# Two-best expert stage: 24 tiles scattered into blocks by expert, 8 tiles multiplied by all experts

**Profile.** How to read it: one execution, slowest core, us unless ns; L and a number is a source line. 1 busy time by engine, 2 the same in 40 slices (tenths; PEclk the granted TensorE clock), 3 DMA queues, 4 the chain that set the end, 5 groups by cost and what they waited for, 6 DMA issues and landing times. The chain is left out here.

```text
span 3142.2 us, 65700 instructions
## 1 busy us (share of the span) xinstructions
PE 2992.7 (95%) x26994; PEld 2217.1 (71%) x27010; DVE 2173.6 (69%) x6079; ACT 1122.2 (36%) x1963; POOL 892.9 (28%) x921
## 2 busy tenths in 40 slices
PE   8998999999899978888999999999999979998999
PEld 6776766666577755667888888888888866776444
DVE  5666356111476689566999989999899984666666
ACT  5654211122466678443222222222222214554000
POOL 1322000233232322002444544445444451332000
PEclk9999999999999999999999999999999989999999
DMA  4011210243410000411000000000000011010000
GB/s 139 29 43 30 61 66 21 76 120 93 120 42 29 16 11 1 148 50 56 4 5 6 5 5 5 5 6 5 5 5 5 6 31 55 29 42 2 14 21 21
DMA packets 79242, 112.36 MB, mean 36 GB/s; under 512 B 11872, under 2 KB 62304, under 8 KB 78560
## 3 DMA queue, kind: packets, MB, share of 16 engines
q1 hardware_dynamic: 71760, 98.58, 9.4%
q0 software_dynamic: 6144, 8.52, 1.4%
q10 hardware_dynamic: 1040, 1.05, 0.1%
HBM read 87.03 MB, written 21.10 MB: 34 GB/s over the span
## 5 line engine op out<-in xcount | busy, mean ns | idle before, releaser
L2213 POOL TENSOR_TENSOR pk_hisig<-pk_hihot,pk_sigs 128x512 f16<-128x512 f16 x512 | 520.8, 1044 | 664.2 <-DVE pk_hihot L2489 662.9
L2311 PE MATMUL pk_ps<-X,dw_downT 128*128 128x256 f32 x2048 | 480.3, 385 | 0.0
L2357 PE MATMUL pk_ps<-ew_up,pk_act_h 128*128 128x256 f32 x2048 | 461.2, 384 | 1.7 <-DVE pk_act_h L2477 1.7
L2357 PEld LDWEIGHTS pk_ps<-ew_up,pk_act_h 128*128 128x128 f32 x2048 | 390.3, 192 | 57.7 <-issue 2.0
L2311 PEld LDWEIGHTS pk_ps<-X,dw_downT 128*128 128x128 f32 x2048 | 380.9, 191 | 60.0 <-issue 14.8
L687 DVE TENSOR_REDUCE a_mx<-a_ps_s 128x8 f32<-128x1024 f32 x192 | 226.3, 1221 | 194.8 <-PE a_ps_s L515 171.2
L2221 ACT ACTIVATE pk_act_h<-pk_ps 128x512 f32<-128x512 f32 x256 | 152.9, 598 | 546.1 <-PE pk_ps L2311 546.1
L2490 DVE TENSOR_TENSOR pk_lohot<-pk_iota_h,pk_ps 128x1024 f16<-128x1024 f16 x256 | 310.7, 1214 | 0.0
L341 ACT ACTIVATE a_pT<-a_ps_s 128x512 f32<-128x512 f32 x384 | 198.0, 605 | 91.5 <-PE a_ps_s L532 91.5
L2691 PE MATMUL mo_ps<-mw_we,mo_xnT 128*128 128x512 f32 x512 | 224.7, 596 | 0.0
L2477 DVE TENSOR_TENSOR pk_act_h<-pk_act_h,pk_ps 128x512 f32<-128x512 f32 x256 | 171.7, 681 | 61.1 <-PE pk_ps L2341 61.1
(11 more groups left out here) (380 smaller groups left out, 5197.0 us busy)
## 6 DMA issues: line engine op xcount, KB each, us to landing
ro_w<-in_L_W SPq DMA_DIRECT2D x16, 1024.0 KB, 7.4
i_ctx_t<-in_ctxT SPq DMA_DIRECT2D x16, 512.0 KB, 4.0
i_side<-in_side SPq DMA_DIRECT2D x16, 512.0 KB, 4.8
row_dram<-sh_row SPq DMA_DIRECT2D x8, 512.0 KB, 3.0
sum_dram<-sh_new SPq DMA_DIRECT2D x8, 512.0 KB, 2.9
X<-sum_dram SPq DMA_DIRECT2D x4, 1024.0 KB, 9.2
wa_ctx_t<-in_ctxT SPq DMA_DIRECT2D x8, 512.0 KB, 4.1
dw_downT<-in_L_downT SPq DMA_DIRECT2D x1, 4096.0 KB, 14.8
```

What stands on the lines that cost most here:

```text
L2213: ins = pool.tensor_tensor(hisig[:, buf, n, :, :, :], hi, sig2.broadcast_to([P, TP, 2, ECH]), ALU.mult)
L2311: ins = pe.matmul(hid.bank(f"h{c}")[:, j * 2 * P:(j + 1) * 2 * P], downT[:, k, e * P:(e + 1) * P], XT[:, p, k, :], start=(k == 0), stop=(k ...
L2357: ins = pe.matmul(tail.bank("y")[:, 0:D], act_h[:, p % 2, c, s * P:(s + 1) * P], up[:, c, :], start=(c == 0), stop=(c == ECH - 1))
```

**Starting point.**

- time, median of 3: 3143.2 us
- profiled execution: 3143.96 us, span 3142.2 us
- TensorE busy in the span: 2992.7 us (95%)
- VectorE, ScalarE, GpSimd busy: 2173.6, 1122.2, 892.9 us
- DMA moved: 112.36 MB
- expert matmuls (`mo_ps<-mw_we,mo_xnT`): 224.7 us, 512 records, first at 2904.5 us
- first transposes of the stage: 2900.1 us

**Task.**

```python
        logits = xf @ gate_w.T
        w, sel = jax.lax.top_k(logits, TOP_K)          # TOP_K = 2 of 8
        w = jax.nn.softmax(w.astype(jnp.float32), axis=1).astype(xf.dtype)
        n = xf.shape[0]                                # 4096
        w_full = jnp.zeros((n, NUM_EXPERTS), dtype=xf.dtype)
        w_full = w_full.at[jnp.arange(n)[:, None], sel].add(w)
        expert_out = jnp.einsum('nc,edc->ned', xf, expert_w)   # expert_w: 8 x 256 x 256
        out = jnp.einsum('ne,ned->nd', w_full, expert_out)
    ...
    x = x + _L3_ffn_ref(_layernorm(x, axis=-1), L3_ffn_gate_w, L3_ffn_expert_w)
```

**Change tried.** Groups 6 and 7 (8 tiles) keep the old way, in which every expert multiplies every row. The other 24 tiles go in three chunks of eight tiles. For a chunk, the choices of all eight tiles are worked out at once. Two small matmuls (a strict triangle of ones, and all ones) with scans on VectorE give each row a position in a region ordered by expert, each expert's part rounded up to blocks of 128 rows. GpSimd writes each tile's normalised rows twice, by indirect DMA, to their positions in DRAM (16 transfers a chunk). The 24 blocks of a chunk (16 full ones' worth of rows and up to eight for rounding) are then taken in 12 pairs: loaded five pairs ahead, turned, multiplied each by the one expert that a table in SBUF names (TensorE loads that entry into a register), copied by ScalarE and stored to DRAM. At the end GpSimd gathers each row's two products, and VectorE adds them to `X` with their weights. All regions are filled with zeros by three transfers of the SyncE queue while the product-key stage finishes its first tiles. The normalisation moves to ScalarE. The loops over groups are unrolled in both kernels.

```diff
@@ -2187,9 +2189,15 @@
                     sp.wait_ge(x_stored[t // G], 16)
                 if t >= 2:
                     tail.wait_taken(sp, t - 2, "y")
+                if t >= 2 and t - 2 < len(blank):
+                    rows = blank[t - 2].rearrange("(p r) n -> p r n", p=P)
+                    sp.wait_ge(zero_ready, 1)
+                    sp.dma_start(rows, zero[:, :].rearrange("p (a n) -> p a n", a=1).broadcast_to(rows.shape)).then_inc(
+                        blanked, 16)
                 sp.dma_start(xo[:, t % 2, :], x_dram[:, t * D:(t + 1) * D]).then_inc(xo_loaded[t % 2], 16)
             hid.wait_full(sp, PAIRS - 1, f"h{UNITS - 1}")
             late.load(sp)
+            sp.wait_ge(blanked, 16 * len(blank))
 
         @block.gpsimd
         def _(pool):
...
+MOE_SENT = 6
+MOE_SIDE = 2
+MOE_CHUNKS = MOE_SENT // MOE_SIDE
+MOE_PAIRS = (2 * MOE_SIDE * G + MOE) // 2
+MOE_BLOCKS = 2 * MOE_PAIRS
+MOE_REGION = MOE_BLOCKS * P
+MOE_AHEAD = 5
+MOE_BATCH = MOE_SIDE * G
...
+            for c in range(MOE_CHUNKS):
+                pool.wait_ge(pos_ready, c + 1)
+                for i in range(MOE_BATCH):
+                    for n in range(2):
+                        pool.indirect_dma_start(
+                            out=sent[c][:, :], in_=xn[:, c * MOE_SIDE + i // G, i % G, :], in_offset=None,
+                            out_offset=bass.IndirectOffsetOnAxis(ap=pos_i[:, c, i, n:n + 1], axis=0)).then_inc(
+                                sent_done[c], 16)
+            for g in range(MOE_SENT):
+                c = g // MOE_SIDE
+                if g % MOE_SIDE == 0:
+                    for s in range(4):
+                        pool.wait_ge(kept[s], 16 * len([n for n in range((c + 1) * MOE_PAIRS) if n % 4 == s]))
+                if g >= 2:
+                    pool.wait_ge(sums_ready, g - 1)
+                for u in range(G):
+                    for n in range(2):
+                        at = (g % MOE_SIDE) * G + u
+                        pool.indirect_dma_start(
+                            out=got[:, g % 2, u, n, :], out_offset=None, in_=made[c][:, :],
+                            in_offset=bass.IndirectOffsetOnAxis(ap=pos_i[:, c, at, n:n + 1], axis=0)).then_inc(
+                                gathered[g % 2], 16)
+
...
+            def turned(n):
+                src = xt.arrived(act)
+                xt.take(act.activation(xbT[:, n % 2, :, :, :].rearrange("p h k n -> p (h k n)"), src[:, :], ACT.Copy))
+
+            def products(n):
+                src = ys.arrived(act)
+                if n >= 4:
+                    act.wait_ge(kept[n % 4], 16 * (n // 4))
+                ys.take(act.activation(yb[:, n % 4, :, :].rearrange("p h n -> p (h n)"), src[:, :], ACT.Copy))
+
+            layer_norm_scale(act, None, keep, rstd, rstd_sq, None)
+            act.wait_ge(nmr_ready, 1)
+            norm(0)
+            norm(1)
+            columns(0)
+            columns(1)
+            norm(6)
+            logits(0)
+            norm(7)
+            ratio(0)
+            columns(6)
...
+            for n in range(MOE_CHUNKS * MOE_PAIRS):
+                if n in (1, 2):
+                    columns(3 + n)
+                if n == 3:
+                    logits(2)
+                if n == 5:
+                    ratio(2)
+                if n + 1 < MOE_CHUNKS * MOE_PAIRS:
+                    turned(n + 1)
+                products(n)
+
...
+            def ranks(b):
+                if b == 0:
+                    pe.wait_ge(consts, 4)
+                pe.wait_ge(hot_ready, b + 1)
+                dst = small.empty(pe)
+                size = MOE * MOE_BATCH
+                moving = both[:, :, :].rearrange("p e i -> p (e i)")
+                pe.matmul(dst[:, 0:size], before[:, :], moving, start=True, stop=True)
+                small.filled(pe.matmul(dst[:, size:2 * size], ones[:, :], moving, start=True, stop=True))
+
...
+            def turned(n):
+                dst = xt.empty(pe)
+                pe.wait_ge(loaded[n % (MOE_AHEAD + 1)], 16 * (n // (MOE_AHEAD + 1) + 1))
+                for h in range(2):
+                    for k in range(KC):
+                        at = (h * KC + k) * P
+                        ins = pe.transpose(dst[:, at:at + P], xb[:, n % (MOE_AHEAD + 1), h, k * P:(k + 1) * P], ident[:, :])
+                turn_use[n] = xt.filled(ins)
+
+            def experts_of(n):
+                c, p = n // MOE_PAIRS, n % MOE_PAIRS
+                if p == 0:
+                    pe.wait_ge(table_ready, c + 1)
+                return [pe.value_load(table[0:1, c, j:j + 1], min_val=0, max_val=MOE - 1)
+                        for j in (2 * p, 2 * p + 1)]
+
+            def products(n, experts):
+                dst = ys.empty(pe)
+                xt.wait_taken(pe, turn_use[n])
+                for h in range(2):
+                    for k in range(KC):
+                        ins = pe.matmul(dst[:, h * D:(h + 1) * D], xbT[:, n % 2, h, k, :],
+                                        we[:, k, bass.ds(experts[h], 1), :].rearrange("p e n -> p (e n)"),
+                                        start=(k == 0), stop=(k == KC - 1))
+                ys.filled(ins)
+
+            columns(0)
+            columns(1)
+            logits(0)
+            turned_logits(0)
+            columns(6)
+            columns(7)
+            logits(dense)
+            ranks(0)
+            turned_logits(dense)
+            columns(2)
+            columns(3)
+            logits(1)
+            for u in range(G):
+                for q in range(MOE // 2):
+                    two_experts(6, u, q)
+                    if u == 0 and q == 0:
+                        turned_logits(1)
+                    if u == 1 and q == 3:
+                        ranks(1)
+            experts = experts_of(0)
+            turned(0)
+            for n in range(MOE_CHUNKS * MOE_PAIRS):
+                if n in (1, 2):
+                    columns(3 + n)
+                if n == 3:
+                    logits(2)
+                if n == 4:
+                    turned_logits(2)
+                if n == 8:
+                    ranks(2)
+                if n + 1 < MOE_CHUNKS * MOE_PAIRS:
+                    turned(n + 1)
+                products(n, experts)
+                if n + 1 < MOE_CHUNKS * MOE_PAIRS:
+                    experts = experts_of(n + 1)
+            for u in range(G):
+                for q in range(MOE // 2):
+                    two_experts(7, u, q)
+
...
+            def ranks(c):
+                src = small.arrived(dve)
+                size = MOE * MOE_BATCH
+                step(dve.tensor_copy(tot[:, :, :], src[:, size:2 * size].rearrange("p (e i) -> p e i", e=MOE)))
+                step(dve.tensor_tensor_scan(upto[:, :, :].rearrange("p e i -> p (e i)"),
+                                            carry[:, :, :].rearrange("p e i -> p (e i)"),
+                                            tot[:, :, :].rearrange("p e i -> p (e i)"), 0.0, ALU.mult, ALU.add))
+                dve.tensor_scalar(need[:, :], upto[:, :, MOE_BATCH - 1], float(P - 1), None, ALU.add)
+                step(dve.tensor_tensor(place[:, :, :], upto[:, :, :], tot[:, :, :], ALU.subtract))
+                n = small.take(dve.tensor_tensor(place[:, :, :], src[:, 0:size].rearrange("p (e i) -> p e i", e=MOE),
+                                                 place[:, :, :], ALU.add))
+                small.wait_taken(dve, n)
+
...
+            def positions(c):
+                step(dve.tensor_tensor(place[:, :, :], place[:, :, :], over_tiles(begin[:, :]), ALU.add))
+                for n in range(2):
+                    ins = dve.tensor_tensor(at_e[:, n, :, :], place[:, :, :], hot[:, n, :, :], ALU.mult)
+                step(ins)
+                for n in range(2):
+                    ins = dve.tensor_reduce(pos[:, :, n], at_e[:, n, :, :].rearrange("p e i -> p i e"), AX_X, ALU.add)
+                step(ins)
+                dve.tensor_copy(pos_i[:, c, :, :], pos[:, :, :]).then_inc(pos_ready, 1)
+
+            def blocks(c):
+                each = [P, MOE_BLOCKS, MOE]
...
+            def sums(g):
+                dve.wait_ge(gathered[g % 2], 2 * 16 * G * (g // 2 + 1))
+                for n in range(2):
+                    for u in range(G):
+                        t, i = g * G + u, (g % MOE_SIDE) * G + u
+                        ins = dve.scalar_tensor_tensor(X[:, t, :], got[:, g % 2, u, n, :],
+                                                       pair[:, g // MOE_SIDE, n, i:i + 1], X[:, t, :], ALU.mult,
+                                                       ALU.add)
+                    step(ins)
+                dve.sem_inc(sums_ready, 1)
+                dve.sem_inc(out_ready, 1)
...
+            layer_norm_scale(None, dve, keep, rstd, rstd_sq, setup)
+            dve.scalar_tensor_tensor(nmr[:, :], MV[:, :, 0], -1.0, rstd[:, :], ALU.mult, ALU.mult).then_inc(nmr_ready, 1)
+            dve.wait_ge(consts, 4)
+            best(0)
```

(165 more changed lines are left out.)

293 lines of the change are left out of this document (160 added, 133 removed).

**Outcome.** The kernel now needs 1.8% less time.

The changed kernel took 3087.7 us (median of four, 3086.2 to 3088.2) against 3143.4 us for the kernel before, a ratio of 0.982 (95% interval 0.9806 to 0.9834). The prediction was 3089 us, with a range of 3066 to 3120 us.

What follows compares the result with a forecast made beforehand. TensorE was taken to bound the last stage: 158 us of work plus waits of 12 us (opening), 10 us (register loads, hand-overs) and 8 us (end), 188 us, 54 less than before; 3089 us, range 3066 to 3120.

Steps and rivals of the forecast that it cites:

- The bound and the cut: Last stage: TensorE sets its time; 256 expert matmuls (224.7 us) become 56 us dense and 84 us for 36 pairs of blocks.
- The pairs: Last stage, 24 sent tiles: 36 pairs of blocks at 2.33 us, 84 us, plus 0.3 us each for register loads and hand-overs.
- Dense group 7: Last four tiles, multiplied by all experts: the last 16 gathers (15 us) were to lie beside it.
- The old small work: TensorE in the last stage: old transposes, logits and small matmuls were to take 18 us.
- The opening: Start of the last stage: normalising and first logits of several groups precede any expert matmul, about 12 us idle.
- The end: After the last matmul: some gathers, sums and a store, 8 us.
- The transfers: DMA queues in the last stage: about 31 MB more, about 120 us of transfers beside 188 us of stage.
- The first scatter: Before the first pair: the first 16 indirect transfers delay it some 18 us, which dense group 6 (28 us) covers.
- The round trip through DRAM: Way to a slower time: with register loads, a pair costs 4 us or more, not 2.6; about 3145 us; slower chance 0.07.
- The zeros: Filling the regions with 9.4 MB beside product-key work was to stay off the path.

**Why the prediction was right.**

**The bound and the cut.** The prediction said that TensorE bounds the last stage and that the change takes most of its work away: 64 dense matmuls of 0.878 us in place of 256, and 36 pairs of blocks at 2.33 us. That is the main cause of the outcome. TensorE's expert matmuls fell from 224.7 us to 58.8 us dense plus 68.1 us in the pairs and 22.1 us for the pairs' transposes (some of which overlap), and the stage from 243 to 191 us. The prediction gave TensorE 158 us of work from its first transposes on, and 30 us of idle time; the trace has 162 us and 28 us: 9 us idle up to the first dense matmuls, 1 us in dense group 6 (four of the eight tiles that keep the old way, ahead of the pairs), 5 us in the pairs, 5 us in dense group 7 (the other four, behind the pairs) and 8 us at the end.

**Where luck helped.** The sum came out to 2 us (188 us forecast from the first transposes on, 190 us measured), but two of its parts missed and cancelled. If the small work is split by groups, the prediction's terms give 26 us up to the first dense matmuls, 28 us for dense group 6, 98 us for the pairs, 28 us for dense group 7 and 8 us behind it. Measured were 26, 30, 91, 35 and 8 us. The pairs were 7 us cheaper and dense group 7 was 7 us dearer than counted.

**The pairs.** A pair was put at 2.33 us of work. Where nothing waits, the chain of the changed kernel has 2.17 us: four transposes in a row took 0.44 us, not the 0.58 us counted from the rows of the kernel before. The reads of the expert table into TensorE's registers, with the hand-overs, were put at 0.3 us a pair (10 us) without a row to price them. With experts as constants of the program, and no reads, the transposes of the pairs took 79.8 us in place of 87.6 us, 0.22 us a pair; with four PSUM banks for dense group 7 in both kernels it was 79.8 against 85.0 us, 0.14 us a pair. So the price was of the right size, and somewhat high. The whole time fell by 1.4 us with constants alone (3.6 us in the stage), since dense group 7 took 4.3 us longer; with four banks it fell by 3.8 us (4.4 us in the stage).

**Dense group 7.** It took 34.6 us (3043.4 to 3078.0 us) where 28 us were counted. The sum had no term for VectorE, which adds the gathered rows there and meanwhile leaves TensorE's two PSUM banks full. With four banks the group took 27.6 us and the kernel 3082.5 us.

**The old small work.** Put at 18 us, it took about 24 us (13.0 us transposes, 6.4 us logits, 4 us for turning the logits and for the ranks), because it moved into the opening, where TensorE was granted 0.50 of its clock (1.2 GHz of 2.4) and a transpose of 0.27 us took 0.42 us.

**The opening.** The prediction allowed 12 us idle ahead of the expert matmuls, and TensorE was idle for 9 us between its first transposes and then; the dearer small work took up the rest. The expert matmuls began 27 us into the stage. The first dense matmuls were then moved ahead of the next groups' logits, part of the normalising was moved to VectorE, and group 6 got four banks as well as group 7: they began 14.4 us into the stage and the kernel took 3074.2 us, where the same kernel with only group 7's four banks took 3082.5 us. So 8 us of the opening can be had without less work. Which of these edits gives them is not shown.

**The end.** Put at 8 us behind the last matmul, it took 8.4 us (3078.0 to 3086.4 us).

**The transfers.** About 120 us of them were to lie beside 188 us of stage. By the busy share of the DMA engines they took about 112 us, with the stores of the result; but they crowd: the engines were busy for 0.87 of the 91 us of the pairs. There a load of a pair landed in 4.4 us (median) and a gather in 4.0 us, where the prediction had 2.8 us for a gather. The loads were not waited for, since they are issued five pairs ahead. GpSimd was busy for 92 us with its 96 indirect transfers, as forecast, without the 0.30 us between two.

**The first scatter.** The prediction held that dense group 6 covers it. Shown: with that group moved behind the pairs the kernel took 3106.6 us, 18.9 us more, and the chain ran through the scatters of the first eight tiles, their landing and the first load. That way took 24.5 us (2920.7 to 2945.2 us) where the prediction had 18: it left out 0.30 us between two transfers and the load. The 29.6 us of dense group 6 cover that too.

**The round trip through DRAM.** The way to a slower time was a pair of 4 us or more in place of 2.6 us, with a stage of 243 us. By the prediction's own sum 4 us a pair give 188 + 36 x 1.4 = 238 us; 243 us take 4.1 us a pair. The danger is real: with one pair loaded ahead in place of five, a pair took 8.4 us and the kernel 3296.9 us, slower than before the change. With two ahead the kernel took 3131.9 us, with three 3098.3 us. With two ahead a pair took 3.6 us. The lead of five is what keeps the trip off the path.

**The zeros.** Held to be free; the kernel before with only them added took 3144.0 us, a ratio of 1.0001.

**What to carry to other kernels.**

- Sparse routing pays here because the work it removes was on the engine that set the end, and because dense work was left to stand where the sparse path must wait. Price both: the matmuls taken away, and what covers the first scatter and the last gathers.
- Before spending effort on a term inside the pipeline (here 0.14 to 0.22 us a pair), look at what the freed engine runs into next. With two PSUM banks at the end the last dense group gave back 4.3 of 7.8 us; four banks took 5 us off the kernel at once.
- Compare a sum with the trace term by term even when the total fits. Here the total was right to 2 us with two terms off by 7 us each.
- A path through DRAM needs a lead of its landing time plus every step that one in-order queue puts before the next load, and each lost pair of lead costs more than the last.

**What the hardware showed that was not expected.**

- A scatter of 128 rows by indirect DMA takes GpSimd 0.96 us and one with addition 1.57 us in the kernel before (median 1566 ns of 32), while a gather takes 0.95 us; 0.30 us lie between one and the next.
- TensorE's read of one table entry into a register took 294 ns at best and up to 1102 ns in the changed kernel while transfers were under way, and a slow one stalled the matmuls behind it in either place tried.
- With two banks and constants TensorE was idle for 2.5 us between 3045 and 3050 us, and from 3050 to 3055 us its granted clock was 0.54; a kernel without the table reads was 1.4 us faster, where the reads had cost 7.8 us.
